# Other queue orders on TensorE, ScalarE and VectorE in the projection and gate stage of an attention and mixture-of-experts layer

**Profiler page.** How to read it: one execution, slowest core, us unless ns; L and a number is a source line. 1 busy time by engine, 2 the same in 40 slices (tenths; PEclk the granted TensorE clock), 3 DMA queues, 4 the chain that set the end, 5 groups by cost and what they waited for, 6 DMA issues and landing times. The chain is left out here.

```text
span 1407.6 us, 22717 instructions
## 1 busy us (share of the span) xinstructions
PE 1262.3 (90%) x7857; PEld 638.9 (45%) x7857; DVE 1132.8 (80%) x2681; ACT 776.0 (55%) x1098; POOL 276.0 (20%) x382
## 2 busy tenths in 40 slices
PE   8892997999999999999999999999577739999997
PEld 4550132333333333323333333332266639999996
DVE  6994985998988989989899898892177728888886
ACT  2441064666676666666666666668345535545442
POOL 1336001111111111201201201101324321111221
PEclk9995598999999999999999999999899859999999
DMA  6878476131131131131131120000355422343330
GB/s 204 261 244 164 65 148 150 36 91 32 31 91 32 31 91 32 31 91 32 32 91 31 47 75 9 16 9 17 121 180 193 154 93 93 103 152 108 97 106 21
DMA packets 120272, 126.91 MB, mean 90 GB/s; under 512 B 16604, under 2 KB 102751, under 8 KB 120160
## 3 DMA queue, kind: packets, MB, share of 16 engines
q1 hardware_dynamic: 116576, 117.01, 30.1%
q0 software_dynamic: 3584, 8.47, 1.7%
HBM read 83.02 MB, written 48.38 MB: 93 GB/s over the span
## 5 line engine op out<-in xcount | busy, mean ns | idle before, releaser
L626 ACT ACTIVATE probs<-scores 128x1024 f32<-128x1024 f32 (+3 forms) x640 | 539.5, 895 | 332.7 <-PE scores L519 332.2
L681 DVE TENSOR_REDUCE part_max<-ring 128x1 f32<-128x512 f32 x768 | 478.3, 684 | 25.1 <-PE ring L549 23.7
L549 PE MATMUL ring<-k_stack,q_stack 96*128 96x512 bf16 (+3 forms) x1280 | 403.0, 363 | 33.6 <-DMA k_stack<-pieces_d 26.4
L519 PE MATMUL scores<-q_stack,k_stack 99*128 99x512 bf16 (+3 forms) x1280 | 340.6, 351 | 20.4 <-DMA q_stack<-max_rows 16.5
L535 PE MATMUL out_p<-probs,v_s 128*32 128x512 f32 (+3 forms) x2560 | 300.7, 542 | 0.5 <-POOL probs L733 0.3
L549 PEld LDWEIGHTS ring<-k_stack,q_stack 96*128 96x128 bf16 x1280 | 114.2, 97 | 335.9 <-DVE part_max L681 148.0
L675 DVE CUSTOM_DVE_ANT_0 scratch<-ring,mask_s 128x384 f32<-128x384 f32 (+2 forms) x384 | 196.6, 554 | 41.0 <-issue 38.5
L519 PEld LDWEIGHTS scores<-q_stack,k_stack 99*128 99x128 bf16 x1280 | 113.0, 98 | 192.9 <-issue 62.2
L733 POOL TENSOR_SCALAR_AFFINE_SELECT probs<-probs 128x512 f32<-128x512 f32 x128 | 81.5, 637 | 400.3 <-ACT probs L626 397.2
L535 PEld LDWEIGHTS out_p<-probs,v_s 128*32 128x32 f32 x2560 | 50.6, 108 | 88.8 <-issue 56.4
L1415 PE MATMUL psY<-w_hi,h_hi 128*128 128x256 f32 x320 | 90.8, 284 | 0.0
(11 more groups left out here) (114 smaller groups left out, 1412.0 us busy)
## 6 DMA issues: line engine op xcount, KB each, us to landing
w_whole<-w SPq DMA_DIRECT2D x16, 1024.0 KB, 7.4
q_stack<-pieces_d SPq DMA_DIRECT2D x192, 64.0 KB, 3.0
k_stack<-pieces_d SPq DMA_DIRECT2D x192, 64.0 KB, 3.1
v_d<-vt SPq DMA_DIRECT2D x8, 1024.0 KB, 4.6
v_s<-v_d SPq DMA_DIRECT2D x8, 1024.0 KB, 6.1
o_d<-o_s SPq DMA_DIRECT2D x32, 256.0 KB, 2.2
p_o<-o_d SPq DMA_DIRECT2D x8, 1024.0 KB
slots_d<-no_row SPq DMA_DIRECT2D x1, 5200.0 KB, 29.6
```

The lines of the kernel that those rows point to most:

```text
L519: last = nc.tensor.matmul(scores[p][:, hh, off:CHUNK], k_stack[i][0:KROWS, kb // TPC, j, kb % TPC * P:(kb % TPC + 1) * P], q_stack[i][0:KR ...
L549: last = nc.tensor.matmul(slot[:, h * w:(h + 1) * w], q_stack[i][0:SROWS, qt // TPC, j + h, qt % TPC * P:(qt % TPC + 1) * P], k_stack[i][0 ...
L626: nc.scalar.activation(probs[n % NPROB][:, 2 * p:2 * p + 2, off:CHUNK], scores[p][:, :, off:CHUNK], ACT.Exp, scale=SCALE).then_inc(exp_don ...
L681: nc.vector.tensor_reduce(part_max[:, qt, j, t:t + 1], ring[m % 3][:, 0:w], axis=AX.X, op=ALU.max).then_inc(ring_read, 1)
```

**Old kernel.**

- median of 3 runs: 1410.78 us (1409.43 to 1416.87)
- profiled execution, its own time: 1409.43 us
- its span in the trace: 1407.6 us
- busy share of the span: TensorE 90%, VectorE 80%, ScalarE 55%, GpSimd 20%
- granted TensorE clock, mean: 0.943 of full speed
- third stage in the trace: about 1010 to 1140 us; its chunks follow each other every 14 us or so
- 1082 to 1095 us (busy): TensorE 9.36, VectorE 10.61, ScalarE 7.38, GpSimd 6.30 us of 13.00

**Computes.**

```python
def reference(x, W_qkv, b_qkv, W_proj, b_proj, gate_w, w1, b1, w2, b2):
    x = _layernorm(x + attn(x, W_qkv, b_qkv, W_proj, b_proj))   # 16 heads of 16
    # experts
    logits = tokens @ gate_w.T;  probs = softmax(logits)
    expert_idx = argmax(probs);  mask = one_hot(expert_idx, 8)
    ranks = cumsum(mask, axis=0) - 1.0
    keep = (ranks < capacity) * mask                # capacity 640
    h = relu(dispatch @ w1 + b1);  expert_out = h @ w2 + b2
    ans = probs_of_the_expert * expert_out, zero for a dropped token
    return _layernorm(x + ans)
```

**Change tried.** It reorders the queues of three engines in `both`. No instruction is added, removed or resized. On TensorE, the turn of the next chunk's tile 0 moves behind the gate's logits and the projection of tile 3. On ScalarE, the two square roots of chunk n follow each other at the end of its queue part (the second used to follow `copy_yT` of tile 0 in the next part), and the `plain_rows` of chunk n - 1 stand one place earlier, ahead of the copies of tiles 1 and 2. On VectorE, `norm_plain` of chunk n - 1 comes first, the next chunk's `normalise` of tile 0 moves behind `choose` and the last `residual`, and `place` of chunk n - 1 comes before `norm_chunk` of chunk n.

```diff
--- before.py
+++ after.py
@@ -988,11 +988,10 @@
                 turn_x1(n - 1, 1 - i)
                 turn_y(n, 3)
                 project(n, 2)
-                if h_next is not None:
-                    turn_o(n + 1, 1 - i, h_next, 0)
                 gate_logits(n - 1)
                 project(n, 3)
                 if h_next is not None:
+                    turn_o(n + 1, 1 - i, h_next, 0)
                     turn_o(n + 1, 1 - i, h_next, 1)
                 rank_chunk(n - 1)
 
@@ -1023,11 +1022,9 @@
                 act.wait_ge(y_turned, TPC * n + t + 1)
                 nc.scalar.activation(yT[t % 2][:], psB[:], ACT.Copy).then_inc(yT_ready, 1)
 
-            def first_root(n, i):
+            def deviations(n, i):
                 act.wait_ge(mv_ready, TPC * (n + 1))
                 nc.scalar.activation(std[i][:], mv[i][:, :, 1], ACT.Sqrt, bias=eps_s[:]).then_inc(std_ready, 1)
-
-            def second_root(n, i):
                 act.wait_ge(var_step, 2 * (n + 1))
                 nc.scalar.activation(std2[i][:], var2[i][:], ACT.Sqrt, bias=eps_s[:]).then_inc(std2_ready, 1)
 
@@ -1051,24 +1048,22 @@
 
             def both(n, i, h_before):
                 copy_yT(n, 0)
-                second_root(n - 1, 1 - i)
+                plain_rows(n - 1, 1 - i, h_before, (0, 1))
                 copy_yT(n, 1)
-                plain_rows(n - 1, 1 - i, h_before, (0, 1))
+                plain_rows(n - 1, 1 - i, h_before, (2, 3))
                 copy_yT(n, 2)
-                plain_rows(n - 1, 1 - i, h_before, (2, 3))
                 copy_x1T(n - 1)
                 copy_yT(n, 3)
                 exponentials(n - 1)
-                first_root(n, i)
+                deviations(n, i)
 
             for t in range(TPC):
                 copy_yT(0, t)
-            first_root(0, 0)
+            deviations(0, 0)
             for k in range(0, NC3 // 2 - 1):
                 both(2 * k + 1, 1, k)
                 both(2 * k + 2, 0, k)
             both(NC3 - 1, 1, NC3 // 2 - 1)
-            second_root(NC3 - 1, 1)
             copy_x1T(NC3 - 1)
             plain_rows(NC3 - 1, 1, NC3 // 2 - 1, range(TPC))
             exponentials(NC3 - 1)
@@ -1180,20 +1175,19 @@
 
             def both(n, i, h, last=False):
 
+                norm_plain(n - 1, 1 - i)
                 normalise(n, 2)
-                norm_plain(n - 1, 1 - i)
                 residual(n, i, 0)
                 normalise(n, 3)
                 residual(n, i, 1)
                 residual(n, i, 2)
-                if not last:
-                    normalise(n + 1, 0)
                 choose(n - 1)
                 residual(n, i, 3)
                 if not last:
+                    normalise(n + 1, 0)
                     normalise(n + 1, 1)
+                place(n - 1, 1 - i)
                 norm_chunk(n, i, h)
-                place(n - 1, 1 - i)
 
             normalise(0, 0)
             normalise(0, 1)
```

**Forecast.** It took the third stage's chunks as bound by a loop between VectorE and TensorE: 1.4 us for six chunks (8.4), about 0.9 for the last, 1.5 for place at the end, 10.8 less some slack; 1421 us, range 1414 to 1427.

**Effect.** Run time went up by 0.58%.

| | before | changed |
|---|---|---|
| median of 19 runs each | 1411.96 us | 1419.25 us |
| ratio to the kernel before | | 1.0058, 95% interval 1.0042 to 1.0074 (8.2 us) |
| profiled execution, its span | 1407.6 us | 1414.0 us |
| third stage, from the first `normalise` to the last slot index | 119.4 us | 124.0 us |

The change makes the kernel slower by 0.58%. Of the 6.4 us between the two traces 4.6 lie in the third stage. So a trace is compared with another by its chunks, and the kernels by their timed runs.

The account below looks back on a forecast made before the run.

Parts of the forecast that it names:

- 1.4 us in each of six chunks: Third-stage loop: 0.9 us for the late copy of tile 1, net 0.5 us for the moved normalise; 8.4 us over six chunks.
- The normalise behind choose: VectorE: next tile 0's normalise, about 0.65 us, no longer fills the wait for logits; net 0.5 us a chunk added.
- The copy held by the plain rows: ScalarE: two plain rows (0.91 us) awaiting rstd2 precede tile 1's copy; turn of tile 2 starts about 0.9 us later.
- The late second root: ScalarE: root waits behind place, delaying tile 0's copy 1.55 us; about level with tile 0's residual, at most 0.4 us late.
- Place in the tail: VectorE at the stage's end: place stands in front of the last norm_chunk, adding another 1.5 us once.

**Why the prediction had the right sign and nearly the right size, and which of its terms were off.**

The prediction gave 1421 us, some 10 us more than before, by a sum of 1.4 us in each of six chunks, 0.9 in the last and 1.5 at the end; the measured difference is 8.2 us.

**The main cause.** The new orders add waits to the loop in which VectorE, ScalarE and TensorE hand a chunk's tiles around, and they keep the last chunk behind one more piece of VectorE work. The largest proven part is the normalise of the next chunk's tile 0, which now stands behind `choose`: with it and its turn put back alone, the kernel took 1.0026 of the time of before instead of 1.0058, 4.5 of the 8.2 us (uncertain by some 3 us). The two traces agree with this size. Their seven chunk periods add up to 96.6 and 101.7 us, 5.1 us more; `place`, which falls within these periods once more than before, is 1.5 us of it, and the normalise, 0.62 us in each of six chunks, is 3.7. This is a balance: chunk by chunk the differences run from 0.7 us less to 1.8 us more, by where stretches of half clock and stalls fall.

The other 3 us of the 8.2 are not in these two traces, and they go together with TensorE's granted clock, of which the sum had no term. The traced executions had 0.943 and 0.940 of full speed, the timed runs 0.942 and 0.936 in the mean. Among executions of one kernel a lower clock goes with a longer time: the changed kernel took 1415.9 us in the mean of three executions at 0.938 and 1422.8 us in three at 0.934, the kernel before 1407.5 us in sixteen at 0.944 and 1412 us in nine at 0.938 or 0.939. By these figures the lower clock of the changed kernel could go with 5 us or more of the 8.2, an estimate. How much of that is the clock and how much the waits that come with it, the runs don't separate.

**Luck in the size.** The forecast of 10 us came near the measured 8.2 partly by luck. Of its 1.4 us a chunk, 0.9 stood for the plain rows, and no run gave that back as time; the clock, for which it had nothing, filled the place.

**The normalise behind choose.** The prediction said that the normalise of the next tile 0 had filled a wait for the logits, and would cost 0.5 us a chunk elsewhere. It held: choose to the next variance step took 5.20 us, and 4.57 with the turn and the normalise of that tile put back, and the kernel came back by 4.5 us. Like is compared with like here: chunks with 3.4 us at half clock took 14.60 us in the changed kernel, 13.9 to 14.1 with this part put back, and 13.8 to 14.1 before. This is the best proven term.

**The copy held by the plain rows.** The prediction said that two plain rows of 0.91 us in front of the copy of tile 1 would delay the turn of tile 2, and all behind it, by 0.9 us a chunk. This term was mis-sized. The turn did start 0.77 us later against VectorE's residual of tile 0, but TensorE had slack after it: the step to the next residual grew by 0.46 us (1.68 to 2.14), half of the 0.9. Nor was that shown to be a price in time. With the plain rows alone put back behind the copies the kernel took 1.0068 of the time of before, no less than the changed kernel, at a mean clock of 0.937, no lower than the changed kernel's 0.936; and two of its chunks with 3.4 us at half clock took 14.61 and 14.62 us, against 14.60 in the changed kernel. With this part put back and extra matmuls added, the step was 1.70 us in every chunk, and the time was 1.0071: what this step won, the next ones lost, by a late copy that the trace doesn't explain. What these rows cost in the end stays open.

**The late second root.** The prediction had the copy of tile 0 come out about level with VectorE. At full clock it held: TensorE waited 2.40 us for it, and the residual of tile 0 then started 2.23 us after the variance step with no wait shown. At half clock it was later: the same step took 3.31 us in three chunks of the changed kernel. A chunk with half clock for 6.8 us from its start shows it against the kernel before: there the step grew from 3.56 to 3.88 us (`place` included), here from 2.23 to 3.31, and the whole chunk took 13.98 us before and 15.81 changed. Only 0.6 us of that difference is the normalise of the next tile 0.

**Place in the tail.** 1.5 us were forecast. The kernel before with place moved ahead and nothing else took 1.0019 of its time (1.0002 to 1.0036), 2.7 us, and its chunks were about as long as before (14.0 to 14.3 us with 3.4 us at half clock, against 13.8 to 14.1), so place costs once, not in every chunk.

**What was left out.** The sum was made at full clock and for three engines; two things act on top. The first is the granted clock. It fell to half for 3.4 or 6.8 us at a time: seven chunks held 20 us of that before and 26 us in the changed kernel's trace, and the mean granted clock of the timed runs was 0.942 (32 executions) and 0.936 (25). Raised by six extra matmuls a chunk in TensorE's longest wait, it went with a time 0.2% shorter for the kernel before and 0.5% shorter for the changed kernel. The Trainium skill says, on the page TensorE: Matmul & The Clock Gate, in What's actually happening, that "the default state is throttled, and activity releases the throttle"; the runs agree, the kernels with the extra matmuls had 0.949 and 0.947, against 0.942 and 0.936. In both traces five of seven chunks held a stretch at half clock. A chunk of the kernel before took 13.8 to 14.1 us with one, and one of the changed kernel 14.6 us with 3.4 us of it and 15.5 to 15.8 us with 6.8 us, where it takes 13.4 to 13.6 us without.

The second is GpSimd. When its bias add (2.38 us) runs while `choose` multiplies two tiles from SBUF, this 0.19 us instruction is held until the add ends: 1.09 us in one chunk with place put back behind norm_chunk, ended 0.06 us after the add. It evens out chunks at full clock. Without the stall they take 12.4 to 12.7 us with the old orders of ScalarE and TensorE (12.42 and 12.59 us with place alone moved ahead, 12.73 in the kernel before with the stall taken off), 0.7 to 1.2 us less than in the changed kernel. With it they take 13.5 to 13.7 us, no less than in the changed kernel (13.4 to 13.6); so it was in the one such chunk of the kernel before, and in four with the extra matmuls. The Trainium skill's page GPSIMD Engine Reference, in Specifications, lists the SBUF interfaces as shared with VectorE, with contention for instructions with two SBUF inputs; this instruction has two. With place put back alone the kernel came back by 4.5 us, to 1.0026, not by 1.5: its clock was at 0.943 again, while its loop was still long (14.30 us in a chunk at full clock, with this stall of 0.7 to 0.9 us in four of seven chunks), and its traced stage was no shorter than the changed kernel's. The changed kernel's place comes earlier, its scatter and bias add with it, and in its trace `choose` was never held.

**What stays open.** Why the clock's low stretches were fewer with one order than with another was not isolated from the loop's length, and how the 8.2 us split between the loop and the clock is not known: the kernel before and the changed one with extra matmuls are 4 us apart, 7 to 8 with the stalls of the first taken out, and each of these times is uncertain by 2 us or more. The parts don't add up either: two of them gave back 4.5 us each when undone alone, and one of these two, place ahead of norm_chunk, cost 2.7 us when it alone was added to the kernel before.

**What to carry to other kernels.**

Where an instruction fills a wait for another engine, moving it behind the wait can add its whole duration to the loop (0.62 us of 0.65 here); look for a short wait at the head of a step and ask what stands ahead of it. In an in-order queue, a wait for late work in front of a short copy delays the engine that needs the copy; but count that engine's slack before pricing the delay in full (0.9 us became 0.46 here, and undoing it gave no time back). With five engines in one loop, an earlier or later step also moves a GpSimd add against VectorE and the stretches of low clock, so undo one part at a time, expect that parts do not add up, and compare chunks that had the same clock.

**What the runs showed of the hardware.**

- TensorE's granted clock dropped to half in a stage where TensorE was busy about three quarters of the time, with waits of no more than 2.4 us inside the chunks; putting 2.76 us of matmuls into one wait of 2.1 us a chunk left one such drop in seven chunks of the kernel before, where five had one.
- Extra matmuls whose result nobody reads made the kernel before faster: 0.9978 (0.9964 to 0.9992).
- A VectorE instruction of 0.19 us with two SBUF inputs took 0.91 to 1.12 us when a GpSimd add of 128 x 1024 in f32 was running, and ended 0.06 us after it, nine times in nine. In the first chunk the same add held the instructions that write the rows, 3.41 us for 1.38.
